# A fused attention and FFN block on one core: centred projection weights, a residual made from PSUM, x in a ring of four, and new engine orders

### What is the reference?

```python
def attn(x):                        # 16 heads of 16, windows of 64 tokens
    q, k, v = split(x @ w_attn.T)   # w_attn: 768 x 256
    att = softmax((q @ k.T) / 4)    # by window and head
    return (att @ v) @ w_proj.T     # w_proj: 256 x 256

def ffn(x):                         # integer weights, each times 1/127
    h = silu(x @ w_gate.T) * (x @ w_up.T)    # 768 hidden
    return h @ w_down.T

x = x + layernorm(attn(layernorm(x)))
x = x + layernorm(ffn(layernorm(x)))
```

### Which lines change?

- The projection's weights are centred over the output channels as they are turned (wp_neg_mean), so that the projection's output has a mean of zero. The attention norm then needs no subtraction: `residual` makes x2 = projection * rstd + x in one VectorE operation for each half, straight from PSUM, in place of ScalarE's copy of the projection, VectorE's normalisation and the addition.
- x stays in a ring of four buffers, and the copy x_res made by DMA is gone. v_sb, v_stage, probs, inv_sum and ffn_sb have two buffers, the norms' results four.
- var_eps and the negated mean times rstd are made by GpSimd, not by VectorE.
- q, k, v, scores and exponentials of a group come one step earlier than before; its probabilities are turned and applied in the next step, and its projection ends that step.
- All banks but the scores' are shared out anew, the turned probabilities over four banks; the order of work is new on every engine. Each wait of TensorE for a bank is on the latest of its readers.
- The FFN weights are cast on GpSimd and turned between the pieces of the second step. The loop's body holds four steps.

The diff, cut to its core:

```diff
+        RING = 4
+        x_sb = [sb(f"x_sb{i}", [P, TT, C]) for i in range(RING)]
...
+        probs = [[sb(f"probs{i}_{t}", [P, HEADS * WIN]) for t in range(TT)] for i in range(2)]
         score_max = [sb(f"score_max{t}", [P, HEADS]) for t in range(TT)]
+        prob_sum = [sb(f"prob_sum{t}", [P, HEADS]) for t in range(TT)]
...
-        attn_sb, ffn_sb = sb("attn_sb", [P, TT, C]), sb("ffn_sb", [P, TT, C])
+        ffn_sb = [sb(f"ffn_sb{i}", [P, TT, C]) for i in range(2)]
...
+        mean_var = {n: [sb(f"mean_var_{n}{i}", [P, TT, 2]) for i in range(RING)] for n in NORMS}
         var_eps = {n: sb(f"var_eps_{n}", [P, TT]) for n in NORMS}
...
+        rstd = {n: [sb(f"rstd_{n}{i}", [P, TT]) for i in range(RING)] for n in NORMS}
+        neg_mr = {n: [sb(f"neg_mr_{n}{i}", [P, TT]) for i in range(RING)] for n in SHIFTED}
...
+        turn0, turn1, pT_ps, yT_ps = pb("turn0", [P, 512]), pb("turn1", [P, 512]), pb("pT_ps", [P, 512]), pb("yT_ps", [P, 512])
+        XT_AT = pT_ps[:, :]
+        X2T_AT = turn1[:, :]
+        V_AT = score_ps[:, 1, :]
+        Q_AT = turn1[:, :]
+        K_AT = pT_ps[:, :]
+        PR_AT = score_ps[:, 0, :]
+        DN_AT = turn1[:, :]
+        PV_AT = yT_ps[:, :]
+        PT_AT = [turn0[:, :], turn1[:, :], pT_ps[:, :], yT_ps[:, :]]
+        G_AT = [score_ps[:, 2, :], score_ps[:, 1, :], pT_ps[:, :]]
+        U_AT = [turn0[:, :], turn0[:, :], score_ps[:, 3, :]]
...
+                self.number, self.nth = RING * k + c, RING * k + (c + 1)
...
-                step(Group(k, 0))
-                step(Group(k, 1))
+            with eng.Fori(LOOP_FROM // RING, LOOP_TO // RING) as k:
+                for c in range(RING):
+                    step(Group(k, c))
...
+        PROJ_TURN, FFN_TURN = 3, 4
...
+        W_BANKS = [turn0[:, :], yT_ps[:, :], turn1[:, :], score_ps[:, 2, :]]
+        W_BANKS += [W_BANKS[n % 2] for n in range(len(TURNS) - len(W_BANKS))]
+        weights = (wT_lo_done, len(TURNS))
+        attn_weights = (wT_lo_done, FFN_TURN)
...
+                a, c, e = s.shift(1), s.shift(-1), s.shift(-2)
+                if a.live:
+                    place_values(a)
+                if c.live and c.shift(4).live:
+                    load(c.shift(4))
+                if e.live:
...
+            def scale(norm, g):
...
+                ahead(pool, g.nth)
+                pool.wait_ge(ident_set, 2)
+                pool.wait_ge(mean_var_done[norm], g.nth)
+                pool.tensor_scalar(var_eps[norm][:, :], g.of(mean_var[norm])[:, :, 1], LN_EPS, None, ALU.add)\
+                    .then_inc(var_eps_done[norm], 1)
+                pool.wait_ge(var_eps_done[norm], g.nth)
+                pool.tensor_tensor(g.of(rstd[norm])[:, :], var_eps[norm][:, :], minus_half[:, :], ALU.pow)\
+                    .then_inc(rstd_done[norm], 1)
+                if norm not in SHIFTED:
                     return
...
             def step(s):
...
+                f, a, b, c, e = s.shift(2), s.shift(1), s, s.shift(-1), s.shift(-2)
+                if b.live:
+                    scale_probs(b, 2)
+                if c.live:
+                    scale("attn", c)
+                if b.live:
+                    scale_probs(b, 3)
+                if f.live:
+                    scale("in", f)
+                if c.live:
+                    scale("mid", c)
                 if e.live:
                     h_low(e, 2)
...
+                    h_low(e, 1)
+                    h_low(e, 0)
+                    scale("ffn", e)
+                if a.live:
+                    scale_probs(a, 0)
+                    scale_probs(a, 1)
+                if e.live:
+                    add_ffn(e)
...
             step(Group(0, -2))
...
+                pool.wait_ge(w_loaded[2 + i], 16)
+                pool.tensor_copy(to[:, :, :], of[:, :, :]).then_inc(w_cast, 1)
+            for s in range(-1, FLAG_STEP + 1):
+                step(Group(0, s))
...
             def step(s, low=True):
...
+                f, a, b, c, e = s.shift(2), s.shift(1), s, s.shift(-1), s.shift(-2)
+                if a.live:
+                    pe.wait_ge(*latest((gated_done[1], e), (scores_out[1], b), (scores_out[0], b), (v_out, b), attn_weights))
+                    values(a)
+                if at(s, -1):
+                    for n in range(4, 7):
+                        turn_weights(n)
+                if a.live:
+                    pe.wait_ge(*latest((gated_done[2], e), (xT_lo_done, a), attn_weights))
+                    keys(a)
+                if at(s, -1):
+                    for n in range(7, 10):
+                        turn_weights(n)
+                if a.live:
+                    pe.wait_ge(*latest((ffn_out, s.shift(-3)), (x2T_lo_done, e), (pT_out[1], c), (q_out, b), attn_weights))
+                    queries(a)
+                if e.live:
+                    pe.wait_ge(*latest((h_done[1], e), weights))
+                    up(e, 0, low)
+                if a.live:
+                    pe.wait_ge(*latest((x2_done, c), (scores_out[1], b), (scores_out[0], b), attn_weights))
+                    pe.wait_ge(*latest((v_out, a), attn_weights))
+                    pe.wait_ge(*latest((gated_done[0], e), (scores_out[1], b), (scores_out[0], b), attn_weights))
+                    pe.wait_ge(*latest((h_done[2], e), (scores_out[1], b), (scores_out[0], b), attn_weights))
+                    scores(a, 0)
+                if b.live:
+                    pe.wait_ge(*latest((q_out, a), (ffn_out, s.shift(-3)), (x2T_lo_done, e), (pT_out[1], c), weights))
+                    turn_probs(b, 1)
+                    pe.wait_ge(*latest((k_out, a), (gated_done[2], e), (xT_lo_done, a), (pT_out[2], c), weights))
+                    turn_probs(b, 2)
+                    pe.wait_ge(*latest((yT_lo_done, c), (pT_out[3], c), weights))
+                    turn_probs(b, 3)
+                    pe.wait_ge(*latest((h_done[0], e), (h_done[1], e), (pT_out[0], c), weights))
+                    turn_probs(b, 0)
+                if c.live:
+                    pe.wait_ge(*latest((pT_out[1], b), (q_out, a), (ffn_out, s.shift(-3)), (x2T_lo_done, e), weights))
+                    turn_x2(c)
+                if f.live:
+                    pe.wait_ge(*latest((pT_out[2], b), (k_out, a), (gated_done[2], e), (xT_lo_done, a), (ident_set, 2)))
+                    turn_x(f)
+                if at(s, -2):
+                    for n in range(0, FFN_TURN):
+                        turn_weights(n)
+                if b.live:
+                    pe.wait_ge(*latest((pT_out[3], b), weights))
+                    weigh_values(b, 1)
+                    weigh_values(b, 2)
+                    weigh_values(b, 0)
+                if a.live:
+                    pe.wait_ge(*latest((scores_out[0], a), attn_weights))
+                    scores(a, 1)
+                if at(s, -1):
+                    for n in range(10, 13):
+                        turn_weights(n)
+                if b.live:
+                    weigh_values(b, 3)
+                if e.live:
+                    pe.wait_ge(*latest((x2T_lo_done, c), (pT_out[1], b), (q_out, a), (ffn_out, s.shift(-3)), weights))
+                    down(e, low)
+                if c.live:
+                    pe.wait_ge(*latest((scores_out[1], a), (scores_out[0], a), (h_done[2], e), weights))
+                    up(c, 2, low)
+                    pe.wait_ge(*latest((pT_out[0], b), (h_done[0], e), (h_done[1], e), weights))
+                    up(c, 1, low)
+                    pe.wait_ge(*latest((scores_out[1], a), (scores_out[0], a), (v_out, a), (gated_done[1], e), weights))
+                    gate(c, 1, low)
+                    pe.wait_ge(*latest((xT_lo_done, f), (pT_out[2], b), (k_out, a), (gated_done[2], e), weights))
+                    gate(c, 2, low)
+                if b.live:
+                    pe.wait_ge(*latest((scores_out[1], a), (scores_out[0], a), (x2_done, c), weights))
+                    project(b)
+                if c.live:
+                    pe.wait_ge(*latest((scores_out[1], a), (scores_out[0], a), (gated_done[0], e), weights))
+                    gate(c, 0, low)
...
+            pe.wait_ge(ident_set, 2)
             first_steps(step)
...
+            pe.wait_ge(pool_set, 2)
+            pe.wait_ge(*latest((pT_out[0], Group(0, 0)), weights))
+            sum_low_sizes()
             pe.wait_ge(any_low_set, 2)
             flag = pe.value_load(any_low[0:1, 0:1], min_val=0, max_val=1)
-            with pe.If(flag > 0):
+            with pe.If(flag < 1):
+                other_steps(pe, lambda s: step(s, low=False))
+            with pe.Else():
                 other_steps(pe, lambda s: step(s, low=True))
...
+            def weights_high(n):
+                act.wait_ge(wT_done, n + 1)
+                _, _, hi, _ = TURNS[n]
+                if n != PROJ_TURN:
+                    copy(hi, split(W_BANKS[n]), wT_hi_done)
+                    return
+                act.wait_ge(wp_mean_done, 1)
```

(259 more changed lines are left out.)

578 lines of the change are left out of this document (171 added, 407 removed).

### Where does the old version spend its time?

One profiled execution on the slowest core, in us unless ns is written; L12 is line 12 of the kernel. 1 busy time (PEld: TensorE's weight loads), 2 busy tenths in 40 slices (PEclk: granted clock), 3 DMA queues, 4 the chain that ended last, 5 costly groups with the idle time before them and its releaser, 6 DMA issues.

```text
span 1507.2 us, 46511 instructions
## 1 busy us (share of the span) xinstructions
PE 1340.2 (89%) x17462; PEld 1238.9 (82%) x17462; DVE 1321.6 (88%) x2835; ACT 940.4 (62%) x1621; POOL 820.4 (54%) x905
## 2 busy tenths in 40 slices
PE   5799999999999999999999999999999999999984
PEld 4688888888888888888888888888888888888884
DVE  4588999999999999999999999999999999999883
ACT  5466666666666666666666666666666666666652
POOL 0255565555555556556556556556556556555553
PEclk8799999999999999999999999999999999999997
DMA  3111111111111111111111111011011111111110
GB/s 119 44 44 31 56 56 35 49 56 38 46 56 42 42 56 44 40 56 47 37 56 49 35 56 56 28 56 56 28 56 56 33 50 56 36 47 56 36 30 22
DMA packets 67443, 71.03 MB, mean 47 GB/s; under 512 B 7248, under 2 KB 58960, under 8 KB 67408
## 3 DMA queue, kind: packets, MB, share of 16 engines
q1 hardware_dynamic: 67408, 70.55, 15.4%
HBM read 20.19 MB, written 16.78 MB: 25 GB/s over the span
## 4 chain that ended last, share of the span: by engine, by line
PE 43%; DVE 22%; ACT 18%; issue 13%; POOL 1%; DVEq 1%; DMA 1%; ACTq 0%; SPq 0%; POOLq 0%
PE turn L377 21%; PE score_ps L377 9%; DVE probs L742 5%; PE turn L360 5%; DVE score_max L736 5%; PE pT_ps L418 5%; DVE h_sb L767 4%; ACT ffn_sb L581 4%; ACT probs L592 4%; PE yT_ps L431 3%; DVE prob_sum L749 3%; ACT hT_hi L576 3%; ACT yT_hi L576 2%; ACT v_stage L576 2%; ACT pT L576 2%
## 5 line engine op out<-in xcount | busy, mean ns | idle before, releaser
L298 POOL TENSOR_TENSOR probs<-probs,inv_sum 128x512 f32<-128x512 f32 x256 | 294.3, 1169 | 415.5 <-DVE inv_sum L754 415.5
L304 POOL TENSOR_TENSOR hT_lo<-h_sb,hT_hi 128x512 fp32r<-128x512 f32 x192 | 247.9, 1291 | 74.5 <-ACT hT_hi L576 74.4
L377 PE MATMUL turn<-wd_hi,hT_hi 128*128 128x256 f32 x768 | 188.9, 288 | 5.9 <-POOL hT_lo L304 5.9
L576 ACT ACTIVATE pT<-pT_ps 128x512 f32<-128x512 f32 x256 | 152.1, 594 | 56.5 <-PE pT_ps L418 56.5
L377 PE MATMUL turn<-wd_hi,hT_lo 128*128 128x256 f32 x768 | 183.3, 281 | 0.0
L749 DVE TENSOR_REDUCE prob_sum<-probs 128x16 f32<-128x1024 f32 x128 | 156.2, 1220 | 21.1 <-ACT probs L592 21.1
L576 ACT ACTIVATE hT_hi<-h_sb 128x512 fp32r<-128x512 f32 x192 | 120.7, 629 | 85.6 <-DVE h_sb L767 85.4
L418 PE MATMUL pT_ps<-ident,probs 128*128 128x128 f32 x1024 | 156.3, 275 | 7.5 <-POOL probs L298 6.0
L736 DVE TENSOR_REDUCE score_max<-score_ps 128x16 f32<-128x1024 f32 x128 | 155.3, 1213 | 4.3 <-PE score_ps L404 4.3
L742 DVE TENSOR_TENSOR probs<-score_ps,score_max 128x1024 f32<-128x1024 f32 x128 | 156.0, 1219 | 2.2
L377 PE MATMUL turn<-xT_hi,wa_hi 128*128 128x256 f32 x512 | 154.9, 303 | 2.1 <-DVE xT_lo L704 1.4
(11 more groups left out here) (144 smaller groups left out, 4289.5 us busy)
## 6 DMA issues: line engine op xcount, KB each, us to landing
x_sb<-in_L_attn_x_dram SPq DMA_DIRECT2D x64, 256.0 KB, 2.8
x_res<-x_sb SPq DMA_DIRECT2D x64, 256.0 KB, 2.3
v_sb<-v_stage SPq DMA_DIRECT2D x256, 64.0 KB, 2.0
out_dram<-out_sb SPq DMA_DIRECT2D x64, 256.0 KB, 2.2
wa_raw<-in_L_attn_w_attn_dram SPq DMA_DIRECT2D x1, 768.0 KB, 4.9
wg_int<-in_L_ffn_w_gate_dram SPq DMA_DIRECT2D x1, 768.0 KB, 7.4
wu_int<-in_L_ffn_w_up_dram SPq DMA_DIRECT2D x1, 768.0 KB, 9.2
wd_int<-in_L_ffn_w_down_dram SPq DMA_DIRECT2D x1, 768.0 KB, 10.5
```

The source lines that it names most:

```text
L298: pool.tensor_tensor(p[:, m], p[:, m], inv[:, m].unsqueeze(3).broadcast_to([P, 4, 2, WIN]), ALU.mult).then_inc(probs_scaled, 1)
L304: pool.tensor_tensor(hT_lo[:, j, :, :], h_sb[:, j, :].rearrange("p (b t) -> p b t", b=2), hT_hi[:, j, :, :].bitcast(f32), ALU.subtract).th ...
L377: mm = pe.matmul(out_ap, x, y, start=(i == 0 and k == 0), stop=(i == n - 1 and k == len(products) - 1))
L576: act.activation(to, of, ACT.Copy, scale=scale).then_inc(done, 1)
```

### How fast was the old version?

| | before |
|---|---|
| time, median of 3 runs | 1509.38 us |
| span of the profiled execution | 1507.2 us |
| TensorE (PE) busy | 1340.2 us, 89% |
| VectorE (DVE) busy | 1321.6 us, 88% |
| ScalarE (ACT) busy | 940.4 us, 62% |
| GpSimd (POOL) busy | 820.4 us, 54% |
| stretch 200 to 1400 us: PE, DVE, ACT, POOL busy | 1101.2, 1097.5, 772.6, 684.1 us |
| granted TensorE clock in that stretch, share of full speed | 1.00 |
| granted clock from 0 to 40 us, and from 40 to 60 us | 0.84, 0.67 |
| chain that ended last: PE, DVE, ACT, issue | 43%, 22%, 18%, 13% |

### What was expected?

Every engine was taken to be in demand in the loop, TensorE and VectorE most. 22.4 - 1.8 + 0.6 = 21.2 us a group saves 77 us, the start 8: 1509 - 77 - 8 = 1424 us, range 1388 to 1480.

### Did it help?

New time over old: 1.0224, so slower.

The changed kernel takes 1544.4 us (median; 1543.3 to 1545.9): slower than before by a ratio of 1.0224, 95% interval 1.0208 to 1.0241. Forecast were 1424 us, with a range of 1388 to 1480.

The account below looks back on a forecast made before the run.

Parts of the forecast that it names:

- The step that failed: VectorE in the loop: removed work takes some 2.7 us a group off, to about 17.8 us.
- 0.6 us of new waits: TensorE in the loop: waits added per group, with VectorE awaiting second scores and the residual freeing a score bank.
- the 1038 ns: VectorE's negated mean of the FFN norm, counted as 1.04 us a group of work that the change removes.
- GpSimd has room to spare: GpSimd in the loop: it gets the small operations, with room to spare; no time was added for it.
- TensorE at about 21 us a step: TensorE in the loop: bare work 20.6 us a group, about 21 us through a step under the new orders.
- The rival, code fetched anew at each pass: Four-step loop body: 14 passes each stop 6.75 us, 95 us, about 1520 us in all; chance of slower 0.09.
- Some 8 us were to be saved at the start: Start of the kernel: FFN weights no longer precede the first group, saving some 8 us, an estimate.

### Why was the prediction wrong?

**The main cause of the slowdown.** The new orders put the two operations that write x2n, the result of the middle norm (VectorE, from SBUF to SBUF with scalars alone), beside GpSimd's subtractions that make the hidden layer's low parts, and x2n is kept waiting until those end: 1238 ns each in the mean, where the same operation took 401 ns before, when GpSimd ran nothing beside it. As x2n lies on the cycle of waits that sets the period of a step (from x2n through the softmax, the variance of the FFN norm and GpSimd's queue back to x2n, 22.5 us), this collision costs some 100 us: with GpSimd made to wait until x2n is written, and nothing else changed, the kernel took 1444.1 us in place of 1544.4, which is 4.5% faster than the kernel before. That it is a matter of the form of the operation was shown by giving x2n a second output, the sum over its row: beside the same subtractions it then took 537 ns each, and the kernel 1436.9 us.

The Trainium skill ("SBUF — State Buffer", section "Who interferes with whom") says that VectorE's two-port modes, which a tensor_scalar between SBUF tensors can enter, and GpSimd lock each other out for a whole instruction, whoever comes first, and that the form that writes out its accumulator is excepted. The traces agree on both: 2.63 us for the pair behind GpSimd's two operations of 1.29, and 1.00 us for the excepted form. One detail is finer than the rule: each held operation ended 0.15 us after GpSimd's, sooner than the 0.40 us that it takes alone.

**The step that failed.** The forecast followed the new orders with the durations of before: VectorE's work was to fall by 2.7 us a group to 17.8, every operation that stays was left at its old duration, and 0.6 us of new waits were added for TensorE, which gave 21.2 us a group. What goes did go, but x2n did not keep its 401 ns. In the changed kernel VectorE was busy 1042.6 us of the 1200 from 200 to 1400 us, 19.9 us in a mean step of 22.85, and TensorE waited 77.0 us there for x2n alone, 1.5 us a step. (With GpSimd made to wait for x2n, and TensorE's loop back at a body of two steps, VectorE was busy 955.0 us in 1100, 18.3 us in a step of 21.1, so that the fall was somewhat too large on paper too.) An operation's duration is not its own alone when two engines can keep each other out, and the new order of GpSimd was weighed by its sum, not by what it runs at the moment x2n starts.

The sign was in the rows of before: the negated mean of the FFN norm took 1038 ns and that of the input norm 169, at the same 2 elements a row. The first ran beside GpSimd's scaling of the probabilities, whose second operation began with it, and ended 0.03 us after it (kernel before, start and us):

```profile
701.80 1.07 DVE L722 TENSOR_SCALAR neg_mean_ffn<-mean_var_ffn 128x2 f32<-128x2 f32 x1
...
700.79 2.06 POOL L298 TENSOR_TENSOR probs<-probs,inv_sum 128x512 f32<-128x512 f32 x2 [5.07 <-DVE inv_sum L754]
```

The prediction counted the 1038 ns as work that the change removes; by these times it was mostly such a wait, and the change brought a longer one.

**"GpSimd has room to spare."** It is busy 58% of the span, but its order closes the cycle: from the variance of the FFN norm to the scale of the middle norm it works 10.9 us with no idle time over 0.2 us, and behind the low parts that follow it idles 8.8. With its 1.29 us addition moved out of that stretch, and x2n in most steps as slow as ever, the kernel took 1484.8 us, 60 us less. Room in an engine's average says nothing about a queue that is on the cycle.

**TensorE at about 21 us a step.** This was right, in its size and nearly so in its parts: with GpSimd waiting for x2n and TensorE's loop at two steps, steps take 21.1 us, where 21.2 were forecast, and TensorE was busy 1057.3 us in 1100, 20.3 us a step, where 20.6 were counted.

**What the collision costs beyond itself.** With TensorE's loop body at two steps, so that it never stops to wait for its loop's code, and x2n beside the low parts, a step takes 22.5 us, or some 23.4 us in 24 of 63. TensorE idles 1.97 us for x2n in each; in some steps its granted clock then falls to 0.50, 1.2 GHz, about a microsecond after it has begun again, and the second scores take 1.16 us in place of 0.70. All of the 24 long steps hold such a fall, and of the others only the last three. Against 21.1 us, the 1.4 us in every step are 88 us, and the 0.9 us in 24 steps 22 us: together the 110 us between 1543.5 and 1433.0 us, the times of this kernel with the collision and without it.

**The rival, code fetched anew at each pass.** The prediction named it as the strongest way to a slower kernel: 14 passes of the four-step body, each with a stop of 6.75 us, about 1520 us. It does happen: the instruction queue moved 2.82 MB in place of 0.39, and TensorE stopped 13 times from 200 to 1400 us, up to 1.9 us each. But it is not why the kernel is slower. With TensorE's loop back at two steps the queue moved 0.39 MB and the time was 1543.5 us; the stops had hidden behind the collision. With the collision gone they cost 11 us (1444.1 against 1433.0).

The Trainium skill ("Runtime: NRT & Kernel Launch", section "Instruction fetch mechanics") gives TensorE room for 2048 instructions, filled in blocks of 16 KiB. The traces agree: a step has 272 matmuls and as many weight loads, so four steps have 2176, and two 1088; and the 148 packets more carry 2.43 MB, 16.4 KB each.

**The start and the end.** Some 8 us were to be saved at the start. The first x2n starts at 69.5 us, 1.7 us later than before, and the stretch from the last x2n to the end grew from 28.3 to 35.2 us. Which work sets these two was not tried, so their cause stays open.

Of the 120 us between forecast and measurement, 100 went with the collision and 11 more with the code's stops, taken out in this order. The other 9 are the saving at the start that did not come and the longer end, less what steps slightly shorter than forecast gave.

### What carries over to other kernels?

Before an order of work is changed, look at what GpSimd runs at the moment when a plain VectorE operation between SBUF tensors starts, and take the duration of such an operation from a stretch with the same neighbour. Both operations of VectorE here that took three to six times as long as their equals elsewhere in the traces (1238 against 401 ns, 1038 against 169) were kept waiting, although the profile counts that time as busy. GpSimd's work can be held back by a wait if GpSimd idles behind it, or the operation be given another form. And follow the cycle from one step to the next through every engine, the one at 58% too: what lies on it counts, whatever the busy shares say.

### What was not expected of the hardware?

- A second output made the operation faster where it matters: 537 ns beside GpSimd's subtraction against 1238 for the plain form, though 537 against 410 when the plain form is alone.
- A stop and a collision can pay for each other: without the stops for code TensorE waited for x2n 104.4 us in place of 77.0, and the time was 1543.5 us in place of 1544.4.
- The granted clock fell to 0.50 (1.2 GHz) after one idle time of 1.97 us in a stretch in which TensorE was otherwise mostly busy, and in other steps with the same idle time it stayed at 1.00. Two windows of the kernel after show it (stretch, busy us and instructions of PE, PEld, DVE, ACT, POOL; granted clock; DMA share, GB/s):

```profile
622.00:624.00 2.00, 1.71 (x85) 1.40 (x88) 1.82 (x2) 0.77 (x2) 0.03 (x1) 1.00 0.04 8
...
645.00:646.00 1.00, 1.00 (x48) 0.83 (x40) 1.00 (x2) 0.26 (x1) 0.00 (x0) 0.50 0.00 0
```

What tells these steps apart was not tried.
